# Second output projection and expert dispatch merged into one stage of an attention and mixture-of-experts kernel

## The edit

`out2` and dispatch become one function and one block. Its loops run over 8 chunks and two more rounds: in round c TensorE projects chunk c, turns the normalised chunk c-1 and computes its logits, and counts the places of chunk c-2; VectorE follows in the same order. Routing decisions are taken in six batches (chunk 0, chunk 1, 2 and 3, 4 and 5, chunk 6, chunk 7) and no longer in eight. The root of the mean square is taken by chunk (8 calls of GpSimd, before 3). The weights come in 8 pieces through two buffers, and their high part stands ahead of the squares in ScalarE's order. x1 is loaded through four buffers. The bodies of the operations are those of before, with a width of 4 or 8 tiles. The experts' block buffer now lies in the memory of the attention's output; as before, the second slots of four chunks are scattered in the experts' stage.

```diff
+    def project_and_dispatch(name, A, w_dram, base_dram, rest_gain, rows, rms_gain, Wh, Wl, table, counts, idx, mask_q, neg_half):
...
+        LATE = 4
+        EARLY = NCH - LATE
+        BATCHES = [(0, 1), (1, 2)] + [(c, c + 2) for c in range(2, NCH - 2, 2)] + [(NCH - 2, NCH - 1), (NCH - 1, NCH)]
+        MOST = max(b - a for a, b in BATCHES) * TPC
+        BASES = 4
+        batch_of = {c: n for n, (a, b) in enumerate(BATCHES) for c in range(a, b)}
+        ends = {b - 1: n for n, (a, b) in enumerate(BATCHES)}
...
+            PIECE = 2 * WC // NCH
+            raw = s.sb("raw", [P, 2, PIECE])
...
+                    sp.dma_start(W[:, :, :], w_dram.rearrange("(k p) n -> p k n", p=P)).then_inc(w_in, 16)
+                    load_h(0)
+                    load_base(0)
+                    load_h(1)
+                    sp.dma_start(table[:, :], tables).then_inc(table_in, 16)
+                    sp.dma_start(Wg[:, :, :], gate.rearrange("(k p) e -> p k e", p=P)).then_inc(table_in, 16)
+                    sp.dma_start(ids[:, :], token_ids).then_inc(table_in, 16)
+                    for c in range(2):
+                        load_piece(c)
+                    for c in range(1, BASES):
+                        load_base(c)
+                    for c in range(2, NCH):
+                        load_h(c)
+                    for c in range(NCH):
+                        sp.wait_ge(based, c + 1)
+                        sp.dma_start(by_tile(out[0:T, :])[:, tiles(c), :], base[:, c % BASES, :, :]).then_inc(base_out, 16)
+                        if c + 2 < NCH:
+                            sp.wait_ge(w_lo, c + 1)
+                            load_piece(c + 2)
+                        if c + BASES < NCH:
+                            sp.wait_ge(base_out, 16 * (c + 1))
+                            load_base(c + BASES)
+                    sp.wait_ge(base_out, 16 * NCH)
...
+                    for c in range(3):
+                        rms(c)
+                    scatter(0, 0)
+                    rms(3)
+                    scatter(0, 1)
+                    scatter(1, 0)
+                    rms(4)
+                    scatter(1, 1)
+                    for c in range(2, NCH):
+                        if c + 3 < NCH:
+                            rms(c + 3)
                         scatter(c, 0)
                         if c < EARLY:
                             scatter(c, 1)
...
                     turn_out(0)
-                    turn_out(1)
-                    for c in range(RMS_OF[2], NCH):
-                        squares(c)
-                    for c in range(NCH):
-                        if 0 < c and c + 1 < NCH:
+                    for c in range(NCH + 2):
+                        if c - 2 in ends:
+                            exps(ends[c - 2])
+                        if 0 <= c - 1 < NCH:
+                            y_out(c - 1)
+                        if c + 1 < NCH:
                             turn_out(c + 1)
-                        act.wait_ge(step, OPS * c + 2)
-                        nc.scalar.activation(ex[:, :, :], shifted[:, :, :], ACT.Exp).then_inc(exped, 1)
-                        act.wait_ge(raw_in, 32)
-                        nc.scalar.copy(Wh[:, piece(c)], raw[:, piece(c)]).then_inc(w_hi, 1)
+                        if c < NCH:
+                            split_high(c)
+                            squares(c)
...
+                    for c in range(NCH + 2):
+                        if 0 <= c - 1 < NCH:
+                            norm(c - 1)
+                        if c < NCH:
+                            add_up(c)
+                        if c - 2 in ends:
+                            choose(ends[c - 2])
+                        if c < NCH:
+                            rest(c)
+                            split_low(c)
+                        if c - 2 in ends:
+                            position(ends[c - 2])
...
+                    turn_a(0)
+                    pe.wait_ge(w_in, 16)
+                    for c in range(NCH + 2):
+                        if c < NCH:
+                            project_out(c)
+                        if c == 1:
+                            pe.wait_ge(table_in, 48)
+                            pe.wait_ge(ones_set, 1)
+                            pe.wait_ge(tri_done, 1)
+                        if 0 <= c - 1 < NCH:
+                            turn(c - 1)
                         if c + 1 < NCH:
-                            gate_logits(c + 1)
-                        positions(c)
-                        if c + 2 < NCH:
-                            turn(c + 2)
-                    pe.wait_ge(ran, NCH + 1)
-                    nc.tensor.matmul(ps_n[:, :], ones[:, :], run[:, NCH % 2, :], start=True, stop=True).then_inc(counted, 1)
-
-
-    def experts(name, rows, Wh, Wl, table, counts, idx, gain):
+                            turn_a(c + 1)
+                        if 0 <= c - 1 < NCH:
+                            gate_logits(c - 1)
+                        if c - 2 in ends:
+                            positions(ends[c - 2])
...
-    def experts(name, rows, Wh, Wl, table, counts, idx, gain):
+    def experts(name, rows, Wh, Wl, table, counts, idx, gain, scratch):
...
-            block_in = s.sb("block_in", [P, INS, TPC, RW])
+            block_in = scratch[:, 0:INS * TPC * RW].rearrange("p (b j w) -> p b j w", b=INS, j=TPC)
...
-            out_projection("out2", tok_a, wo[1], None, h2_dram, tok_b, None, gain_b, None, None)
-        with ExitStack() as last:
-            Wh, Wl = (keep_sb(last, n, [P, 2 * WC], F32R) for n in ("Wh", "Wl"))
-            table = keep_sb(last, "table", [P, tables.shape[1]])
-            counts = keep_sb(last, "counts", [P, E])
-            idx = keep_sb(last, "idx", [P, TOP_K, NT], U32)
-            dispatch("dispatch", tok_rows, gains[:, 1, :], Wh, Wl, table, counts, idx, mask_q, neg_half)
-            experts("moe", tok_rows, Wh, Wl, table, counts, idx, gain_b)
+            Wh, Wl = (keep_sb(first, n, [P, 2 * WC], F32R) for n in ("Wh", "Wl"))
+            table = keep_sb(first, "table", [P, tables.shape[1]])
+            counts = keep_sb(first, "counts", [P, E])
+            idx = keep_sb(first, "idx", [P, TOP_K, NT], U32)
+            project_and_dispatch("out2", tok_a, wo[1], h2_dram, gain_b, tok_rows, gains[:, 1, :], Wh, Wl, table, counts, idx, mask_q, neg_half)
+            experts("moe", tok_rows, Wh, Wl, table, counts, idx, gain_b, tok_a[:, :, :].rearrange("p t f -> p (t f)"))
```

More of the change, by code:

```diff
@@ L951, in _, with out_projection @@
                             turn_rows(*step.rows)
-    def out_projection(name, A, w_dram, gain, base_dram, X, keep, rest_gain, banks, begin):
+    def out_projection(name, A, w_dram, gain, base_dram, X, keep, banks, begin):
         with Space(name) as s:
@@ L960, in out_projection @@
             gain_out = s.sb("gain_out", [P, TPC, D])
-            x1 = s.sb("x1", [P, NT, D]) if rest_gain is not None else None
-            loaded, x1_in = ([s.sem(f"{n}{i}") for i in range(2)] for n in ("loaded", "x1_in"))
-            gained, based, placed = s.sem("gained"), s.sem("based"), s.sem("placed")
+            loaded = [s.sem(f"loaded{i}") for i in range(2)]
             if banks is None:
@@ L1078, in _ @@
                         mm.then_inc(product, 1)
-    def dispatch(name, rows, rms_gain, Wh, Wl, table, counts, idx, mask_q, neg_half):
+    def project_and_dispatch(name, A, w_dram, base_dram, rest_gain, rows, rms_gain, Wh, Wl, table, counts, idx, mask_q, neg_half):
         X = rows[:, :, 0:D]
-        EARLY = NCH // 2
+        LATE = 4
+        EARLY = NCH - LATE
         OPS = 18
-        RMS_OF = (0, 2, 5, NCH)
+        BATCHES = [(0, 1), (1, 2)] + [(c, c + 2) for c in range(2, NCH - 2, 2)] + [(NCH - 2, NCH - 1), (NCH - 1, NCH)]
[3 more added lines that the diff above has]
+        ends = {b - 1: n for n, (a, b) in enumerate(BATCHES)}
         with Space(name) as s:
+            W = s.sb("W", [P, KD, D])
+            aT = s.sb("aT", [P, 2, KD, CHUNK])
+            gain_out = s.sb("gain_out", [P, TPC, D])
+            base = s.sb("base", [P, BASES, TPC, D])
             Wg = s.sb("Wg", [P, KD, E])
@@ L1101, in dispatch @@
-            above, equal = (s.sb(n, [P, TPC, E, E]) for n in ("above", "equal"))
-            place = s.sb("place", [P, TOP_K, TPC])
-            run, added_up = s.sb("run", [P, 2, E]), s.sb("added_up", [P, E])
[L1104 to L1108, removed]
+            yT = s.sb("yT", [P, KD, CHUNK])
@@ new lines, in project_and_dispatch @@
+            top_m, total_m, rtotal_m, psum_m, rsum_m = (s.sb(n, [P, MOST]) for n in ("top", "total", "rtotal", "psum", "rsum"))
+            shifted_m, probs_m, ex_m, pm_m, rank_m, sel_m, out_of_m, behind_m, before_m = (
+                s.sb(n, [P, MOST, E]) for n in ("shifted", "probs", "ex", "pm", "rank", "sel", "out_of", "behind", "before"))
+            above_m, equal_m = (s.sb(n, [P, MOST, E, E]) for n in ("above", "equal"))
```

(154 more changed lines are left out.)

94 lines of the change are left out of this document (37 added, 57 removed).

## What the kernel has to compute

```python
h = layernorm(x) * (1 + ca) + sa
x = x + ga * attention1(h)                       # x1 below
h = layernorm(x) * (1 + cb) + sb                 # h2 below
# inside the second block
h = h + attention2(rmsnorm(h, g1)) @ wo          # the second output projection
xf = rmsnorm(h, g2)
probs = softmax(xf @ gate)                       # 4 experts
w, idx = top_k(probs, 2);  w = w / sum(w)
moe = sum over e of comb[:, e] * ((silu(xf @ w1[e]) * (xf @ w3[e])) @ w2[e])
x = x + gb * (h + moe)
```

## The kernel as it stood

| what | value |
|---|---|
| time, median of 3 (lowest to highest) | 4147.6 us (4144.23 to 4147.64) |
| time of the profiled execution, and its span | 4141.06 us, 4139.2 us |
| TensorE, VectorE, ScalarE, GpSimd busy over the span | 95%, 81%, 64%, 9% |
| VectorE in `out2`: sum into h, its gain, sum into x1 (8 each) | 9.8, 9.7, 9.8 us |
| VectorE in dispatch: norm (32), low part of the weights (8) | 13.3, 10.8 us |
| ScalarE in `out2` and dispatch: copies of turned chunks (8 + 8), squares (32), high part of the weights (8) | 8.1 + 8.1, 13.3, 9.1 us |
| TensorE in `out2`: turns (64) | 10.1 us |
| TensorE in dispatch: turns (64), counting of places (48 + 16 + 16) | 15.4, 11.4 + 4.8 + 4.7 us |
| first and last scatter that begin late, in the experts' stage | 3609.86 us, 3628.89 us |

### One profiled run, no edit

The page is one execution under the profiler, slowest core; times in us unless marked ns, Lnnn a source line. Parts: engine busy times, 40 slices in busy tenths (PEclk is TensorE's granted clock), DMA queues, the critical chain, the costliest instruction groups (busy, mean ns, idle before and its releaser), DMA issues. The chain is left out here.

```text
span 4139.2 us, 83705 instructions
## 1 busy us (share of the span) xinstructions
PE 3936.2 (95%) x32796; PEld 1960.1 (47%) x32796; DVE 3361.0 (81%) x7098; ACT 2635.8 (64%) x3047; POOL 370.4 (9%) x268
## 2 busy tenths in 40 slices
PE   7899999999999999968999999999999997699998
PEld 5643333333333333555433333333333334588887
DVE  6799999999999996177999999999999943456664
ACT  2227777778777777541477777787778774244443
POOL 3400000000000000053000000000000000622222
PEclk9869999999999999977799999999999998599999
DMA  4641121122111100244012111111110114345552
GB/s 171 146 68 25 36 40 28 25 55 48 25 36 32 21 13 13 89 166 107 11 44 57 49 43 40 33 25 36 39 40 14 24 27 167 121 127 130 133 133 53
DMA packets 150332, 257.72 MB, mean 62 GB/s; under 512 B 22210, under 2 KB 77890, under 8 KB 149059
## 3 DMA queue, kind: packets, MB, share of 16 engines
q1 hardware_dynamic: 135938, 233.89, 22.0%
q0 software_dynamic: 14016, 18.62, 2.4%
HBM read 192.92 MB, written 80.61 MB: 66 GB/s over the span
## 5 line engine op out<-in xcount | busy, mean ns | idle before, releaser
L799 ACT ACTIVATE att_prob<-att_sT 128x1024 f32<-128x1024 f32 (+3 forms) x2304 | 2198.2, 954 | 838.1 <-PE att_sT L899 419.8
L825 DVE TENSOR_REDUCE att_part_max<-att_s_max 128x1 f32<-128x512 f32 x3584 | 2200.2, 685 | 53.6 <-PE att_s_max L884 44.1
L884 PE MATMUL att_s_max<-att_K,att_Q 48*128 48x512 f32 (+3 forms) x4608 | 1711.1, 452 | 44.7 <-DMA att_K<-k_dram 29.1
L899 PE MATMUL att_sT<-att_Q,att_K 50*128 50x512 f32 (+3 forms) x4608 | 1646.0, 432 | 0.0
L920 PE MATMUL att_o_acc<-att_prob,tok_b 128*17 128x256 f32 (+1 forms) x17408 | 1340.3, 380 | 1.1 <-ACT att_prob L799 1.1
L884 PEld LDWEIGHTS att_s_max<-att_K,att_Q 48*128 48x128 f32 x4608 | 734.6, 192 | 935.4 <-DVE att_part_max L825 607.1
L899 PEld LDWEIGHTS att_sT<-att_Q,att_K 50*128 50x128 f32 x4608 | 693.9, 185 | 122.3 <-issue 105.8
L920 PEld LDWEIGHTS att_o_acc<-att_prob,tok_b 128*17 128x17 f32 x17408 | 289.1, 95 | 683.7 <-issue 333.9
L822 DVE CUSTOM_DVE_ANT_0 att_masked_s<-att_s_max,mask_q 128x128 f32<-128x128 f32 (+3 forms) x1024 | 448.2, 487 | 88.4 <-PE att_s_max L884 70.0
L1577 PE MATMUL moe_ps<-moe_YT,Wh 128*128 128x512 f32 x912 | 288.6, 398 | 2.4 <-DVE moe_YT L1478 2.4
L1461 ACT ACTIVATE moe_h<-moe_ps 128x512 f32<-128x512 f32 x114 | 68.4, 600 | 186.7 <-PE moe_ps L1577 186.7
(11 more groups left out here) (195 smaller groups left out, 2848.8 us busy)
## 6 DMA issues: line engine op xcount, KB each, us to landing
att_Q<-q_dram SPq DMA_DIRECT2D x384, 128.0 KB, 3.9
moe_raw<-w_all SPq DMA_DIRECT2D x102, 384.0 KB, 3.4
att_K<-k_dram SPq DMA_DIRECT2D x192, 128.0 KB, 4.0
sorted_dram<-pads SPq DMA_DIRECT2D x40, 528.0 KB, 4.9
q_dram<-qkv_parts SPq DMA_DIRECT2D x32, 512.0 KB, 3.2
moe_block_in<-sorted_dram SPq DMA_DIRECT2D x19, 528.0 KB, 5.8
k_dram<-qkv_parts SPq DMA_DIRECT2D x16, 512.0 KB, 2.8
att_K<-k_dram SPq DMA_DIRECT2D x192, 32.0 KB, 1.9
```

Of the source, the lines that this page charges most:

```text
L799: nc.scalar.activation(prob[:, u % 2, 2 * p:2 * p + 2, off:CHUNK], sT[p][:, :, off:CHUNK], ACT.Exp, scale=DH ** -0.5).then_inc(exp_done, 1)
L825: nc.vector.reduce_max(part_max[:, n % 2, h, j, b:b + 1], bank[i % BANKS][:, 0:w], AX.X).then_inc(item_taken, 1)
L884: nc.tensor.matmul(out[:, 0:w], Q[MAX_ROWS, n % QSLOTS, h, j * P:(j + 1) * P], K[MAX_ROWS, slot, kh(h), 0:w], start=True, stop=True).then_ ...
L899: mm = nc.tensor.matmul(sT[p][:, h % 2, off:CHUNK], K[SCORE_ROWS, slot, kh(h), at:at + P], Q[SCORE_ROWS, n % QSLOTS, h, off:CHUNK], start= ...
```

## Measured

New time over old: 0.9937, so faster.

The changed kernel took 4119.3 us (median of 4 runs, 4116.74 to 4123.86) against 4145.91 us before (4 runs): 26.6 us less, a ratio of 0.9937 with a 95% interval of 0.9922 to 0.9951.

A forecast was written before the change was run, and what follows sets the result against it. About 152 us from the second attention's end to the first late scatter were all on the path, each stage waiting for the one before. Ending scatters near 3590 instead of 3603 us summed to about 15 us less: 4132 us, range 4112 to 4150.

The forecast's parts named there:

- The start of the scatters: Merged stage: GpSimd should begin scattering near 3500 instead of 3534 us, and one junction goes.
- the length of a round: Merged stage: rounds of about 12.5 us at a mixed TensorE clock, putting the eighth sum into h near 3558 us.
- VectorE's 11 to 12 us a round: Merged stage: VectorE's large and small routing operations, with waits for the exponential and the counts, about 11 to 12 us.
- TensorE at a mixed clock: Merged stage: TensorE's work takes about 70 us at full clock, 141 us at half, so 9 to 18 us a round.
- The tail: After the eighth sum: two further rounds and the last four scatters end near 3590 us, before at 3603 us.
- The experts' opening: Start of the experts' stage: it keeps its own opening, late scatters included.
- 71 us of scatters and gaps: GpSimd in the merged stage: 71 us of scatters plus some 15 us of roots from 3500 us, ending near 3590 us.
- The way to the other side: Merged stage: TensorE at half clock throughout, rounds of 17 us, end near 3625 us, kernel 4165 us; slower given 0.11.
- The junction's own share: Between projection and dispatch: a junction leaves TensorE idle for 10 us; merged, one junction goes.

## Looking back

### Why the prediction was right, and where its size was off

The kernel was forecast 15 us faster, at 4132 us; it became 26.6 us faster, at 4119.3 us, inside the range of 4112 to 4150 us.

**The main cause is that the projection now runs in time that the dispatch leaves free.** In the merged stage it costs nothing that can be measured: with its matmuls, turns and copies left out, the changed kernel took 4122.32 us instead of 4119.3 us (with TensorE's clock at 0.50 instead of 0.74 to 0.98, so how much the lower clock took back is open). With the eight projections run ahead of the dispatch in the same block, it took 4162.1 us: the first scatter came 42.5 us later, and nothing was regained behind it (8.8 us of that are waits for buffers that the edit itself caused). So of the 38 us by which scattering starts earlier than before, about 34 us are the overlap's, by estimate (42.5 less 8.8 us); the other 4 us are those of one block with a finer opening (26.3 us from VectorE's last sum to the first scatter with the projections run first, 30.6 us before). The dispatch is a chain that goes around the engines once for each chunk, sum, squares, root, norm, turn, copy, logits, choice, places, and behind it GpSimd's scatters, 66.7 us before. In the merged stage both begin while the projection still runs, the first scatter 45 us before the projection's last matmuls end (3497.81 and 3543.26 us), and the projection fills TensorE's gaps.

**The start of the scatters** was forecast at 3500 us and came at 3497.81 us. For the start before, the forecast took 3534 us; the trace has 3536.64 us. The Trainium skill, "GPSIMD Engine Reference", section 8, Key points, names GpSimd as the only option for indirect DMAs; the trace agrees, with all 64 scatters in GpSimd's rows.

**The step that was off is the length of a round.** "Rounds of about 12.5 us" measured 10.8 us: the first sum into h began at 3469.08 us and the eighth at 3544.88 us, 75.8 us for seven rounds. The forecast put the eighth near 3558 us; these 13 us are as much as the whole miss of 12.7 us. VectorE's 11 to 12 us a round, a term of its own, was close; on it the forecast laid another us for TensorE at a mixed clock. The clock was mixed (0.83 in the three windows from 3490 to 3520 us, 0.74 and 0.75 in the next two), but TensorE added little to the rounds: VectorE waited for its products 4.6 us in all, 0.7 us a round.

**The tail was sized rightly, in part by luck.** Two rounds and four scatters behind the eighth sum were forecast at 32 us, and took 32.8 us (3544.88 to 3577.66 us). With rounds of 10.8 us the same sum would have given 28.6 us; but VectorE waited 8.1 us there for the counting of places, at a clock of 0.50, which the forecast does not name. The experts' opening was unchanged, as forecast: its first late scatter moved from 3609.86 to 3585.02 us, and that is the whole difference of the spans (4139.2 and 4114.8 us) to within half a us.

**GpSimd did not end where it was forecast, near 3590 us, but at 3577.66 us.** The forecast laid 71 us of scatters and gaps and 15 us of roots behind 3500 us. The 71 us held 4.5 us of waiting ahead of the first scatter of before; the scatters took 48.7 us and not 52.4 us; and the eight roots took 10.4 us, three of them before the first scatter. What the forecast left out, waits for squares, took 6.9 us. Still, scattering takes 13 us longer than before (79.9 for 66.7 us). The rows give about 12 of them: five roots between the scatters, 6.8 us; waits for squares, 6.9 us; some 2 us more of waits for decisions; 3.7 us less in the scatters. So of the 38 us by which scattering starts earlier, a third is given back. That another order would save it is not shown: with the projections run first and all roots and squares ahead of the scatters, scattering still took 77.9 us, 13.5 us of it waits for decisions.

**The way to the other side**, TensorE at half clock and rounds of 17 us, did not come. With the projection left out the clock did stay at 0.50, and the rounds took 11.2 us; what half clock does with the projection in was not run. Nor does a run show the clock as the source of the gain: where extra matmuls raised it from 0.50 to 0.84 in dispatch rounds that stood behind the projections, the time stayed (4163.36 and 4162.1 us). The extra matmuls took 40.7 us of TensorE there, so what the clock alone would give stays open.

**The other parts that were tested alone carry nothing measurable.** Eight batches instead of six gave 4120.14 us, the squares ahead of the weights 4120.01 us. The second slots of four chunks were scattered in the experts' stage before as well. The junction's own share stays open, but it is small: before, 4.29 us lay between VectorE's last sum and the first square. The two kernels in one block without overlap (4162.1 us, and 4159.46 us with six buffers, all squares ahead and eight batches) had waits of their own that hid it. Weights in pieces and roots by chunk were not tested alone.

### What to carry to other kernels

When two stages follow each other and one is held by an engine's throughput and the other by a chain around all engines, with another engine behind it, the first can be laid into the gaps of the second; ask what the round's chain needs, and not what the engines sum to. Adding work to an engine that waits can be free, and taking it away can gain nothing, so the test is to leave the work out, and to look at the clock when it is out. A finer order has its price too: here roots, and waits for squares, took 13.7 us between the scatters, about a third of what the early start gained.

### What was not expected of the hardware

TensorE's clock stayed low over a long stretch of work. In the dispatch before, where TensorE turned tiles and multiplied for logits and places, 8.90 of 10 us were busy from 3550 to 3560 us, and the granted clock was 0.50 (1.2 GHz) there as in every window from 3530 to 3610 us. With the projection's matmuls put between the turns and logits of dispatch rounds it was 0.84 over a window with 8.59 us busy: in steps of 1 us, 1.00 in six, 0.50 in two and between them in two. The Trainium skill, "TensorE: Matmul & The Clock Gate", What's actually happening, states two levels for the gate, half and full; the rows agree, with whole windows at 0.50 and at 1.00.

Nor was it expected that this hardly mattered: with the extra matmuls and the higher clock the kernel took 4163.36 us, without them and at the lower clock 4162.1 us.
